# Attention operands of 128 rows, a shift row cleared by transfer, token gathers two blocks ahead, three weight pieces issued later

## The diff under test

Attention: rows 66 to 127 of `kaug` and `qaug` are filled with zeros and rows 64 and 65 of `kaug` with ones, by 14 transfers on SyncE's queue at the start, in place of a memset on GpSimd. Both score matmuls then read all 128 rows. As "q" must not subtract anything, rows 64 and 65 of a `qaug` slot, which hold the maxima of four steps before, are cleared by a new transfer "qz" 0.9 of a step ahead of the step that uses the slot. The maxima's transpose and copy are placed 0.06 and 0.07 of a step later in `ORDER`.

MoE: tokens are gathered for block b + 2 in place of b + 1, and token lists for b + 3 in place of b + 2. Of the five fixed weight pieces issued at the end of attention, three are issued after the last scatter, the first three list gathers and the first two token gathers. Waits for block 0's pieces are split accordingly.

```diff
-            add(g + 0.74, "shiftT", g)
-            add(g + 0.76, "shiftcopy", g)
+            if g >= NQ:
+                add(g - 0.9, "qz", g)
+            add(g + 0.8, "shiftT", g)
+            add(g + 0.83, "shiftcopy", g)
...
+    add(-2.5, "rows")
...
+            elif what == "rows":
+                e.wait_ge(const_ok, 1)
+                for i in range(6):
+                    e.dma_start(out=kaug[64:66, i * 2048:(i + 1) * 2048], in_=tmpa[1][64:66, :].bitcast(BF16)).then_inc(aug_in, 16)
+                    e.dma_start(out=kaug[66:128, i * 2048:(i + 1) * 2048], in_=tmpa[0][66:128, :].bitcast(BF16)).then_inc(aug_in, 16)
+                for i in range(2):
+                    e.dma_start(out=qaug[64:128, i * 2048:(i + 1) * 2048], in_=tmpa[0][64:128, :].bitcast(BF16)).then_inc(aug_in, 16)
+            elif what == "qz":
+                g = a[0]
+                if g == NQ:
+                    e.wait_ge(aug_in, 224)
+                e.wait_ge(k_mm, KCUM[g - NQ + 1])
+                e.dma_start(out=qaug[64:66, (g % NQ) * 2 * W:(g % NQ + 1) * 2 * W], in_=kaug[66:68, 0:2 * W]).then_inc(qz_in[g % 2], 16)
...
-        e.memset(kaug[64:66, :], 1.0).then_inc(aug_ok, 1)
...
-        for j in range(NS, NP):
+        for j in range(NS, NS + 2):
             pool_static(e, wsl[j], j, wf_in[1])
         pool_scatter(e, 3)
...
         pool_x(e, 0)
+        pool_x(e, 1)
+        pool_ids(e, 2)
+        for j in range(NS + 2, NP):
+            pool_static(e, wsl[j], j, wf_in[2])
...
                 pool_bias1(e, b + 1)
-                pool_x(e, b + 1)
             if b + 2 < NB:
-                pool_ids(e, b + 2)
+                pool_x(e, b + 2)
+            if b + 3 < NB:
+                pool_ids(e, b + 3)
...
+                    if g >= NQ:
+                        e.wait_ge(qz_in[g % 2], 16 * ((g - NQ) // 2 + 1))
...
-                    e.matmul(psS[:, 0:512], q, kaug[0:64, h0:h0 + W], start=True, stop=True).then_inc(sc_mm, 1)
+                    e.matmul(psS[:, 0:512], q, kaug[:, h0:h0 + W], start=True, stop=True).then_inc(sc_mm, 1)
...
-                mm = e.matmul(psT[u % 2][:, qs:512], kaug[0:66, h0:h0 + 128], qaug[0:66, q0 + qs:q0 + W],
+                mm = e.matmul(psT[u % 2][:, qs:512], kaug[:, h0:h0 + 128], qaug[:, q0 + qs:q0 + W],
...
-            e.wait_ge(wf_in[0 if j < NS else 1], 16 * NS if j < NS else 16 * (NP - NS))
+            e.wait_ge(*((wf_in[0], 48) if j < 3 else (wf_in[1], 32) if j < 5 else (wf_in[2], 48)))
```

More of the change, by code:

```diff
@@ L52, in key_tile @@
     return n // nk, n % nk + 8 - nk
+NQ = 4
 EVICT = {"qp": "qevict", "kp": "kevict", "v": "vevict", "o": "oevict"}
@@ L273, in build_nc @@
     mark = sb("mark", [128, 8], F32)
-    NQ, NA, NO, NKB = 4, 4, 14, 12
+    NA, NO, NKB = 4, 14, 12
     za = nc.lookup_mloc(mark.name).addr + 32
@@ L344, in build_nc @@
     wv_in, wqk_in, wo_in = [sem("wv0_in"), sem("wv1_in")], [sem("wqk0_in"), sem("wqk1_in"), sem("wqk2_in")], sem("wo_in")
-    iota_ok, const_ok, aug_ok = sem("iota_ok"), sem("const_ok"), sem("aug_ok")
+    iota_ok, const_ok, aug_in = sem("iota_ok"), sem("const_ok"), sem("aug_in")
     idz_st, x1_st = sem("idz_st"), [sem("x10_st"), sem("x11_st")]
@@ L350, in build_nc @@
     sc_mm, mx_ok, hl_ok, hlT_mm, hlc_ok = sem("sc_mm"), sem("mx_ok"), sem("hl_ok"), sem("hlT_mm"), sem("hlc_ok")
+    qz_in = [sem("qz0_in"), sem("qz1_in")]
     shr_in = [sem("shr0_in"), sem("shr1_in")]
@@ L358, in build_nc @@
     b1_in, b2_in, b1a_ok = sem("b1_in"), sem("b2_in"), sem("b1a_ok")
-    wf_in, sf_in = [sem("wf0_in"), sem("wf1_in")], sem("sf_in")
+    wf_in, sf_in = [sem("wf0_in"), sem("wf1_in"), sem("wf2_in")], sem("sf_in")
     w_in, s_in, cp_ok = [sem(f"w{j}_in") for j in range(NP)], [sem(f"s{j}_in") for j in range(NS)], sem("cp_ok")
@@ L413, in sp_main @@
                 if i == 0:
-                    e.wait_ge(const_ok, 1)
                     for h in range(2):
@@ L485, in pool_main @@
                     in_=wout_d[:, :].rearrange("(k p) m -> p k m", p=128)).then_inc(wo_in, 16)
-        e.drain()
-        e.memset(kaug[64:66, :], 1.0).then_inc(aug_ok, 1)
         pool_scatter(e, 0)
@@ L629, in dve_main @@
         e.memset(tmpa[0][:, :], 0.0)
+        e.memset(tmpa[1][:, :].bitcast(BF16), 1.0)
         for i in range(2):
@@ L1238, in pe_main @@
                 h0, h1 = ((g - KC) % NKB * 2 + hh) * W, (g % NKB * 2 + hh) * W
-                q = qaug[0:64, ((g % NQ) * 2 + hh) * W + qt * 128:((g % NQ) * 2 + hh) * W + (qt + 1) * 128]
+                q = qaug[:, ((g % NQ) * 2 + hh) * W + qt * 128:((g % NQ) * 2 + hh) * W + (qt + 1) * 128]
                 if n == 0:
@@ L1244, in pe_main @@
                         e.wait_ge(hlc_ok, g)
+                    else:
+                        e.wait_ge(aug_in, 224)
+                    if g >= NQ:
+                        e.wait_ge(qz_in[g % 2], 16 * ((g - NQ) // 2 + 1))
                 else:
@@ L1248, in pe_main @@
                 if part == 0:
-                    e.matmul(psS[:, 0:512], q, kaug[0:64, h0:h0 + W], start=True, stop=True).then_inc(sc_mm, 1)
+                    e.matmul(psS[:, 0:512], q, kaug[:, h0:h0 + W], start=True, stop=True).then_inc(sc_mm, 1)
                 else:
-                    e.matmul(psS[:, 512:512 + 128 * (qt + 1)], q, kaug[0:64, h1:h1 + 128 * (qt + 1)],
+                    e.matmul(psS[:, 512:512 + 128 * (qt + 1)], q, kaug[:, h1:h1 + 128 * (qt + 1)],
                              start=True, stop=False)
@@ L1268, in pe_main @@
                     if g == 0:
-                        e.wait_ge(aug_ok, 1)
+                        e.wait_ge(aug_in, 224)
                     e.wait_ge(shr_in[g % 2], 32 * (g // 2 + 1))
```

## The computation

```python
x = x + _layernorm(attn(_layernorm(x), w_qkv, w_out))
# attn, per head and chunk c: keys of chunks c-1 and c
scores = einsum('bhcqd,bhckd->bhcqk', qc, kcat) / HD ** 0.5
scores = where(mask, scores, -inf)                  # causal, and no keys before chunk 0
out = einsum('bhcqk,bhckd->bhcqd', softmax(scores), vcat)
# ffn
t = x * rsqrt(mean(x * x) + EPS) * norm_scale
logits = t @ gate_w + gate_b
top_v, top_i = top_k(logits, 2); probs = softmax(top_v)
for e in range(8):
    h = swiglu(t @ mlp1_w[e] + mlp1_b[e])
    acc += w[:, e, None] * (h @ mlp2_w[e] + mlp2_b[e])
x = x + _layernorm(x_in + acc)
```

## Where the time went without the edit

| | |
|---|---|
| time, median of 3 | 2195.15 us (2192.63 to 2207.28) |
| the profiled execution | 2198.83 us; span of its slowest core, core 1, 2197.3 us |
| spans of the 8 cores | 2129.2 to 2197.3 us, mean granted clock 0.857 to 0.877 |
| busy share | TensorE 84%, VectorE 48%, ScalarE 48%, GpSimd 21% |
| "k" matmuls, 66 rows x 512 columns (and fewer) | 448, 186.0 us busy |
| "q" matmuls, 64 rows | 192 + 256, 90.2 + 89.6 us busy |
| "av" matmuls, 128 rows | 448, 186.4 us busy |
| chain of waits: transfer of tokens (xtm) | 5% of the span |

### One profiled run, no edit

How to read it: one execution, slowest core, us unless ns; L and a number is a source line. 1 busy time by engine, 2 the same in 40 slices (tenths; PEclk the granted TensorE clock), 3 DMA queues, 4 the chain that set the end, 5 groups by cost and what they waited for, 6 DMA issues and landing times.

```text
span 2197.3 us, 34393 instructions; the slowest of 8 cores (2129.2 to 2197.3 us)
## 1 busy us (share of the span) xinstructions
PE 1845.8 (84%) x11184; PEld 1076.2 (49%) x11184; DVE 1058.5 (48%) x2178; ACT 1050.9 (48%) x1524; POOL 458.3 (21%) x420
## 2 busy tenths in 40 slices
PE   3688999979988989962899999999998987899940
PEld 1233333323433233331677777667776756677730
DVE  4645665566554456433344444344443433344447
ACT  1143454345443444530555565556554644465537
POOL 1100000010001000012333333333343332233215
PEclk9787888699776588565899999999999998999975
DMA  9421101000000001918578358578584999771444
GB/s 176 103 86 59 49 35 40 33 21 34 35 20 2 20 25 49 196 61 182 117 116 152 76 81 150 97 134 171 95 147 86 155 190 188 151 166 31 128 163 174
DMA packets 75561, 219.50 MB, mean 100 GB/s; under 512 B 30368, under 2 KB 37760, under 8 KB 67840
## 3 DMA queue, kind: packets, MB, share of 16 engines
q0 software_dynamic: 55216, 152.64, 38.8%
q1 hardware_dynamic: 20176, 64.67, 8.1%
HBM read 664.01 MB, written 54.79 MB: 327 GB/s over the span
## 4 chain that ended last, share of the span: by engine, by line
PE 67%; DVE 9%; DMA 7%; issue 6%; DVEq 4%; another core or an unknown queue 3%; ACT 3%; POOL 1%; ACTq 1%; POOLq 0%; SPq 0%
PE psT L1352 12%; PE psO L1352 12%; PE psS L1365 6%; PE psP L1365 6%; PE psP L1170 5%; DMA xtm<-t2d,idt 5%; PE psT L1273 4%; PE psO L1292 3%; PE psS L1249 3%; PE psS L1251 3%; PE psP L1182 3%; PE psP L1199 2%; PE psP L1220 2%; PE psS L1253 2%
## 5 line engine op out<-in xcount | busy, mean ns | idle before, releaser
L1048 ACT ACTIVATE attnT<-psT 128x512 bf16<-128x512 f32 x448 | 222.9, 506 | 413.7 <-PE psT L1276 198.4
L931 DVE TENSOR_SCALAR tl<-psO,b1all 128x256 f32<-128x256 f32 x368 | 161.2, 480 | 536.6 <-PE psO L1352 382.5
L679 DVE TENSOR_REDUCE mxv<-psS 128x1 f32<-128x512 f32 (+1 forms) x448 | 254.9, 576 | 319.9 <-PE psS L1249 158.0
L1352 PE MATMUL psO<-xfm,wsl 128*128 128x256 bf16 x2944 | 359.8, 273 | 17.5 <-issue 16.4
L1110 ACT COPY wsl<-stg 128x3072 bf16<-128x3072 bf16 x132 | 363.0, 2750 | 0.0
L1352 PE MATMUL psT<-xfm,wsl 128*128 128x256 bf16 x2944 | 358.0, 276 | 2.1 <-ACT xfm L1064 1.2
L1079 ACT ACTIVATE su<-psT,b1all 128x256 f32<-128x256 f32 x368 | 154.5, 471 | 408.6 <-PE psT L1352 299.5
L1352 PEld LDWEIGHTS psT<-xfm,wsl 128*128 128x128 bf16 x2944 | 290.4, 99 | 73.0 <-issue 3.5
L1352 PEld LDWEIGHTS psO<-xfm,wsl 128*128 128x128 bf16 x2944 | 286.5, 98 | 60.4 <-issue 27.4
L1365 PE MATMUL psS<-wsl,hb 128*128 128x512 bf16 x736 | 219.6, 380 | 7.9 <-DVE hb L937 7.8
L1365 PE MATMUL psP<-wsl,hb 128*128 128x512 bf16 x736 | 219.8, 380 | 0.0
(11 more groups left out here) (201 smaller groups left out, 2039.9 us busy)
## 6 DMA issues: line engine op xcount, KB each, us to landing
wsl<-wpk POOLq DMA_DIRECT2D x8, 1536.0 KB, 23.9
xln<-x SPq DMA_DIRECT2D x16, 512.0 KB, 5.5
acc<-tmpa SPq DMA_DIRECT2D x16, 512.0 KB, 3.6
xre<-x SPq DMA_DIRECT2D x16, 512.0 KB, 3.6
x<-xre SPq DMA_DIRECT2D x16, 512.0 KB, 2.6
x1b<-x SPq DMA_DIRECT2D x16, 512.0 KB, 6.7
zt<-acc SPq DMA_DIRECT2D x16, 512.0 KB, 9.8
y<-x1b SPq DMA_DIRECT2D x16, 512.0 KB, 2.6
```

The costliest lines, as they stand in the source:

```text
L679: e.tensor_reduce(mxv[:, m:m + 1], psS[:, r], AX.X, OP.max).then_inc(mx_ok, 1)
L931: e.tensor_scalar(l[:, hc * B:(hc + 1) * B], psL[sl][:, hc * B:(hc + 1) * B], b1all[:, c:c + 1], LIMIT, OP.add, OP.min)
L1048: e.activation(attnT[:, (u % NA) * W + qs:(u % NA + 1) * W], psT[u % 2][:, qs:512], AF.Exp).then_inc(p_ok, 1)
L1352: mm = e.matmul(ps[sl][:, hc * B:(hc + 1) * B], wsl[j][:, off + kc * 256 + hc * 128:off + kc * 256 + (hc + 1) * 128], xfm[b % 2][:, kc * B ...
```

## A guess before measuring

The prediction took attention to be paced by TensorE's granted clock, lowered by narrow operands, not by idle time. From 2195 us, less 100, 15 and 20 us, plus 5 us, it reached 2065 us, range 2010 to 2165.

## Timing with the edit

New time over old: 0.9511, so faster.

| | before | changed kernel |
|---|---|---|
| time, median | 2206.7 us (6 runs) | 2100.44 us (6 runs) |
| ratio | 1 | 0.9511, 95% interval 0.9457 to 0.9564 |
| mean granted clock by core | 0.857 to 0.877 | 0.900 to 0.912 |
| spans of the cores, profiled execution | 2129.2 to 2197.3 us | 2027.4 to 2133.2 us |

The kernel became 4.9% faster, 108 us of 2206.7. In some executions the cores of one die run slower at a lower granted clock; the ratios, and the times given one by one in the experiments, leave these out, and as cores 0 to 3 were slowed in MoE in the profiled execution of the change (2135.04 us beside 2090.86 to 2106.39), stages outside attention are read from core 5.

A forecast was written before the change was run, and what follows sets the result against it.

The forecast's parts named there:

- Narrow operands count as little activity, so the clock is low: Attention: 64- and 66-row matmuls halve the clock; filling to 128 rows lifts it to about 0.95 to 1.0.
- TensorE is busy, so the clock paces it: Attention: TensorE busy 50.75 of 55 us, as busy in slower slices, so the clock and not idle time sets the pace.
- the attention term: Attention's 820 us shrink by about 15%, 125 us, at the higher clock; 100 us after VectorE takes back a fifth.
- a fifth for VectorE's chain of maxima: Attention: VectorE's maximum chain, busy 55%, takes back a fifth of the 125 us, leaving 100 us.
- a slope of matmul rate over clock: Attention: from (0.59, 159) and (0.94, 234), about 214 more matmuls per unit of clock; 200 at 0.78, 236 at 0.95.
- The row transfers cost 5 us: Start of attention: the added transfers, 2 MB of rows once and 4 KB per step, cost 5 us at the first step.
- 15 us at MoE's start and 20 us inside it: MoE: 15 us from the token-list scatter behind fewer weight pieces; 20 us of 30 us token waits from gathering one block earlier.
- little of that returns: MoE start: of the some 15 us gained, little comes back as a wait for the three late weight pieces.
- The rival of the forecast: Whole kernel: clock stays, lowered by dependency gaps; clears delay scores about 1 us in 32 steps; 30 us return; about 2205 us.

## Looking back

### Why the prediction was right, and where its reasons were not

The forecast was 2065 us, with a range of 2010 to 2165 us and 90% for faster by over 1%. Measured were 2100.44 us and a ratio of 0.9511. Direction and range held, though the point was 35 us too low.

**The main cause.** The change is faster because the score matmuls read more than 64 rows: "q", the scores made for the maxima, read 64 rows before, and "k", the scores made again for the softmax, 66. With only their reads cut back, and all else of the change kept, the kernel took 1.0014 times the time of before (interval 0.9967 to 1.006): all of the gain is lost. The attention stage, from its first k matmul to its last, takes 730.6 us in the change (mean of the 8 cores) and 836.2 us with the reads cut back. Of these 106 us about half is a gap around 64-row matmuls that goes away, and about half comes with a higher clock.

**"Narrow operands count as little activity, so the clock is low": half of it.** The forecast read the low clock (0.59 to 0.71 in slices where TensorE was busy nearly all the time) as a matter of rows read, took it to be all that paced attention, and treated the 64-row and the 66-row matmuls as one case. They are two. At full clock, a 512-column matmul next to a 64-row one is followed 0.31 us later by its neighbour, next to a 66-row or 128-row one 0.22 us later, on either side of q: the weight load is no longer made under the matmul before. The price of this gap is read from two runs on one chip at the same mean clock, 0.87: with q at 64 rows and k at 128 the stage took 795.3 us, with q at 128 and k at 66 it took 743.5 us, 52 us less. There are 448 q matmuls; 448 x 2 x 0.1 us would be 90 us, an estimate, as some of them follow a wait that hides the gap. TensorE's record shows these gaps as busy time, since a matmul's duration (0.38 us) is longer than the time to the next start. That is why "TensorE is busy, so the clock paces it" looked sound and was not.

**What is true of the clock.** With q kept at 64 rows, and so with the gap, widening k from 66 to 128 rows lifted the clock of the stage from 0.79 to 0.87 and shortened it from 836.2 to 795.3 us, 41 us, though on different chips. With q already wide, widening k lifted it from 0.87 to 0.90 and brought another 13 us, again on different chips. So the clock did follow the reads, to 0.90 and not to the forecast 0.95. Two rows more for q alone (66 in place of 64, k at 66 as ever) closed the gap and lifted the clock too, from 0.79 to 0.83, and brought 77 of the 106 us by the mean of the cores (98 of 105 on core 1); that is the price of both together. By the slowest core, 66 rows in both took 0.964 of the time of before and the full change 0.951, a difference of 29 us, on different chips. Why the clock rises is not shown: closing the gap and reading more rows both raised it.

The Trainium skill, in "TensorE: Matmul & The Clock Gate", section "The mechanism", says that a weight load overlaps matmuls in flight only when its row group differs, or when it goes to the background weight buffer. These traces go against the first condition taken alone: loads for the same full rows overlap (0.22 us from start to start). Which buffer a load goes to they do not tell, and no run has two loads for separate rows; a 64-row load shares its rows with the 128-row matmul ahead of it, and it does not overlap (0.31 us).

**The size of the attention term.** The forecast was 125 us less a fifth for VectorE's chain of maxima, 100 us. The measured terms were 107.2 us on core 5 and 111 us by the two ratios. That the size came out nearly right is luck: it was taken from a slope of matmul rate over clock, which had the gap and the clock mixed in it, and the clock rose less than forecast. The fifth for VectorE was real in kind: TensorE's waits for the maxima at the start of q matmuls in attention rose on core 1 from 33 us (17.2 and 16.1) to 75 us (43.1 and 31.4), so VectorE's chain holds TensorE up more than it did.

**"The row transfers cost 5 us": the term that was mis-sized most.** The 14 transfers that fill the added rows cost 27 us on core 5 (first k at 116.8 us in place of 90.2). The forecast priced their bytes and not their place: SyncE issues in order, the fifth input tile stood behind 14 transfers on full DMA engines and was issued at 61.27 us, and VectorE waited 37.3 us for it. With the filling done by memsets on VectorE the first k came at 84.3 us, and the kernel took 2061.65 and 2070.52 us, 0.940 of before. The Trainium skill says in "DMA: Bandwidth & Descriptors", section "Issuing engines are not separate DMA queues", that transfers issued by different engines share the same 16 DMA engines and interleave. The trace agrees as far as it goes: weights that GpSimd had issued and SyncE's row transfers moved at the same time, at a DMA share of 1.13, and single issues of SyncE took up to 8.03 us. How much of that is the weights and how much the row transfers themselves, no run separates.

**"15 us at MoE's start and 20 us inside it": 18 us in all.** The MoE part alone on the kernel before gave 0.9916 (0.9857 to 0.9976), 18 us of the 35. The earlier start was larger than forecast (core 5 reached its first token transposes, the start of MoE on TensorE, 22 to 23 us sooner after attention), and the waits for tokens inside MoE went (28.8 us of core 5). The step that failed is "little of that returns". It looked for the price of issuing three weight pieces late in waits for these pieces; it was paid by what is queued behind them. Block 0's bias landed 29.83 us after its issue, and TensorE stood 23.6 us. Moving the bias gather ahead brought little of this back (0.950, against 0.951; core 5 waited 18.9 us in place of 24.5): ScalarE, on core 1, then waited 18.4 us for block 1's staged weights behind the same pieces.

**The sum.** Forecast -100 - 15 - 20 + 5 = -130 us; on core 5 it was -107.2 - 23.3 - 1.7 + 26.6 = -105.6 us. The rival of the forecast, no effect on the clock and 2205 us, did not come true.

### What to carry to other kernels

A matmul that contracts 64 rows and stands among matmuls of 128 can cost more than its columns: here 0.1 us on each side, 52 us over 448 of them, gone with 66 rows. Read start-to-start times of neighbours at the same clock before a low clock is blamed, because busy time hides such gaps. And ask of each transfer that is added or moved what stands behind it in its queue, not only how many bytes it has.

### What the runs showed of the hardware that was not expected

- A 64-row matmul breaks the overlap of weight load and matmul with 128-row neighbours (0.31 us between starts of 512 columns at full clock, where 0.22 is usual; 0.57 and 0.54 at the granted clock of 0.50, where 0.43 is usual); a 66-row matmul does not.
- The gap around 448 such matmuls cost 52 us of the attention stage at a mean clock of 0.87: 795.3 us with 64 rows in q and 128 in k, 743.5 us with 128 in q and 66 in k (mean of the 8 cores).
- The granted clock of the stage rose with both the rows read and the closed gap: 0.79 with 64 and 66 rows (q and k), 0.83 with 66 and 66, 0.87 with 64 and 128 as with 128 and 66, 0.90 with 128 and 128. All are means of stretches at 1.2 and 2.4 GHz.
